# Delta-rule preparation: which engine multiplies the queries with the keys

## The diff under test

The elementwise products of keys with queries (index 1 of `prod`) become three instructions of GpSimd for each chunk, of 384, 256 and 128 elements per partition. VectorE's three instructions keep only the products of keys with keys and shrink from 768, 512 and 256 elements to 384, 256 and 128. A new semaphore, `crossed`, is waited for by TensorE ahead of the second and third thirds of the products; VectorE no longer waits for the queries.

```diff
@@ tensor
                         def products(c, thirds):
                             pe.wait_ge(prod_ready, c + 1)
                             after(pe, h_ready, c)
+                            if thirds != (0,):
+                                pe.wait_ge(crossed, c + 1)
@@ gpsimd
+                    @block.gpsimd
+                    def _(pool):
+
+                        for c in range(NC):
+                            pool.wait_ge(k_ready, c + 1)
+                            pool.wait_ge(q_ready, c + 1)
+                            after(pool, h_ready, c - 1)
+                            for st, (lo, hi) in enumerate(ST):
+                                last = pool.tensor_tensor(
+                                    prod[:, c % 2, 1, lo:hi, :], kq[:, c, 1, st + 1:SUB, :],
+                                    kq[:, c, 0, st:st + 1, :].broadcast_to((P, hi - lo, NQ)), ALU.mult)
+                            last.then_inc(crossed, 1)
@@ vector, keys(c)
                             dve.wait_ge(k_ready, c + 1)
-                            dve.wait_ge(q_ready, c + 1)
                             after(dve, h_ready, c - 1)
                             for st, (lo, hi) in enumerate(ST):
                                 last = dve.tensor_tensor(
-                                    prod[:, c % 2, :, lo:hi, :], kq[:, c, :, st + 1:SUB, :],
-                                    kq[:, c, 0:1, st:st + 1, :].broadcast_to((P, 2, hi - lo, NQ)), ALU.mult)
+                                    prod[:, c % 2, 0, lo:hi, :], kq[:, c, 0, st + 1:SUB, :],
+                                    kq[:, c, 0, st:st + 1, :].broadcast_to((P, hi - lo, NQ)), ALU.mult)
                             last.then_inc(prod_ready, 1)
```

More of the change, by code:

```diff
@@ L1442, in build @@
                 (k_full, k_sq, n_full, rooted, v_full, u_ready, q_full, q_ready, k_ready, w_ready, prod_ready, pp_full,
-                 g_ready, h_ready, solved, chain, invt_ready, invw_ready, i_full, inv_ready) = (
+                 g_ready, h_ready, solved, chain, invt_ready, invw_ready, i_full, inv_ready, crossed) = (
                     sem(n) for n in ("k_full k_sq n_full rooted v_full u_ready q_full q_ready k_ready w_ready "
                                      "prod_ready pp_full g_ready h_ready solved chain2 invt_ready invw_ready i_full "
-                                     "inv_ready").split())
+                                     "inv_ready crossed").split())
                 def after(engine, signal, count):
```

## The computation

```python
k = k / jnp.maximum(jnp.linalg.norm(k, axis=-1, keepdims=True), 1e-12)
...
def out_step(M, xs):
    qt, kt, vt = xs
    yt = jnp.einsum('bhnde,bhne->bhnd', M, qt)
    Mk = jnp.einsum('bhnde,bhne->bhnd', M, kt)
    kouter = kt[..., None, :]
    M = M - alpha * (Mk[..., None] * kouter) + beta * (vt[..., None] * kouter)
    return (M, yt)
```

## Where the time went without the edit

| | |
|---|---|
| median of three executions | 1277.82 us (1275.15 to 1282.51) |
| profiled execution | 1275.75 us, its span 1274.0 us |
| TensorE busy | 1066.6 us (84%) |
| VectorE busy | 1048.4 us (82%) |
| ScalarE busy | 816.0 us (64%) |
| GpSimd busy | 224.7 us (18%) |
| preparation stage of the delta rule | about 762 to 837 us from the span's start |
| VectorE in the stretch 794 to 815 us | 20.32 us busy of 21 |
| TensorE in the same stretch | 19.60 us busy of 21 |
| GpSimd in the same stretch | 0.00 us |

### Its profile

The page is one execution under the profiler, slowest core; times in us unless marked ns, Lnnn a source line. Parts: engine busy times, 40 slices in busy tenths (PEclk is TensorE's granted clock), DMA queues, the critical chain, the costliest instruction groups (busy, mean ns, idle before and its releaser), DMA issues. The chain is left out here.

```text
span 1274.0 us, 20094 instructions
## 1 busy us (share of the span) xinstructions
PE 1066.6 (84%) x6555; PEld 809.8 (64%) x6555; DVE 1048.4 (82%) x2876; ACT 816.0 (64%) x1541; POOL 224.7 (18%) x549
## 2 busy tenths in 40 slices
PE   3699999996876999999999959879888888456786
PEld 2355555554755778888888835468777777344565
DVE  6588888886566698778777766969999999979996
ACT  3477777775576989999999967644444444126341
POOL 1266666653221000000000000000000000002330
PEclk9999999998699999999999989989999999778897
DMA  3151111100000132111121100000000000000000
GB/s 116 57 178 54 54 50 56 53 8 1 1 1 1 50 112 75 42 50 49 43 69 50 34 9 1 1 1 1 1 1 1 1 1 1 1 18 1 17 25 25
DMA packets 36056, 41.69 MB, mean 33 GB/s; under 512 B 3008, under 2 KB 25264, under 8 KB 35952
## 3 DMA queue, kind: packets, MB, share of 16 engines
q1 hardware_dynamic: 35952, 40.41, 10.2%
HBM read 33.40 MB, written 7.00 MB: 32 GB/s over the span
## 5 line engine op out<-in xcount | busy, mean ns | idle before, releaser
L1209 DVE TENSOR_TENSOR ffn_hl<-ffn_hid,ffn_hh 128x512 fp32r<-128x512 f32 x256 | 173.4, 689 | 83.8 <-ACT ffn_hh L1150 81.6
L1142 ACT ACTIVATE ffn_hid<-bank,ffn_b1T 128x512 f32<-128x512 f32 x256 | 176.1, 688 | 32.5 <-PE bank L1048 25.5
L1732 ACT ACTIVATE delta_kwq<-bank 128x512 f32<-128x512 f32 x192 | 107.1, 604 | 121.7 <-DVE delta_corr L1762 82.7
L2041 POOL TENSOR_TENSOR fp_hid<-fp_silu,fp_up 128x352 f32<-128x352 f32 x32 | 34.5, 1097 | 808.3 <-ACT fp_up L1970 756.2
L1150 ACT ACTIVATE ffn_hh<-ffn_hid 128x512 fp32r<-128x512 f32 x256 | 161.9, 632 | 8.2
L673 ACT ACTIVATE att_prob<-bank 128x384 f32<-128x384 f32 x256 | 111.7, 488 | 61.7 <-PE bank L503 59.6
L777 DVE TENSOR_REDUCE att_mx<-bank 128x6 f32<-128x768 f32 x128 | 121.8, 953 | 23.6 <-PE bank L489 23.5
L1679 PE MATMUL bank<-delta_kq,delta_sel 128*128 128x256 f32 x512 | 116.2, 381 | 0.0
L738 POOL TENSOR_SCALAR_AFFINE_SELECT att_prob<-att_prob 128x256 f32<-128x256 f32 x256 | 100.2, 408 | 71.2 <-ACT att_prob L673 71.1
L1046 PE MATMUL bank<-ffn_xh,ffn_w1h 128*128 128x512 f32 x256 | 106.0, 414 | 0.0
L1679 PEld LDWEIGHTS bank<-delta_kq,delta_sel 128*128 128x128 f32 x512 | 96.2, 190 | 12.5
(11 more groups left out here) (242 smaller groups left out, 2408.2 us busy)
## 6 DMA issues: line engine op xcount, KB each, us to landing
ffnw_w1n<-gates SPq DMA_DIRECT2D x64, 256.0 KB, 3.2
att_stack<-att_halves SPq DMA_DIRECT2D x64, 128.0 KB, 2.6
att_halves<-att_xs SPq DMA_DIRECT2D x16, 256.0 KB, 2.2
x<-in_L_attn_x SPq DMA_DIRECT2D x4, 512.0 KB, 6.4
ffnw_w2n<-in_L_ffn_w SPq DMA_DIRECT2D x1, 2048.0 KB
out_x<-x SPq DMA_DIRECT2D x8, 256.0 KB, 2.2
fp4w<-ffnw_w2n SPq DMA_DIRECT2D x1, 560.0 KB, 3.1
const<-in_const SPq DMA_DIRECT2D x1, 400.0 KB
```

The lines of the kernel that those rows point to most:

```text
L1142: act.activation(hid[:, n % 4, :], bank[n % 4][:, :], ACT.Gelu_apprx_tanh, bias=b1T[:, n:n + 1]).then_inc(hid_ready, 1)
L1209: dve.tensor_tensor(hl[:, n % 4, :], hid[:, n % 4, :], hh[:, n % 4, :].bitcast(F32), ALU.subtract).then_inc(hl_ready, 1)
L1732: act.activation(to[:, e:e + 2], bank[RING[m % EARLY]][:, :].rearrange("p (e m b) -> p e m b", e=2, b=B), ACT.Identity).then_inc(spread_in, 1)
```

## Timing with the edit

The edit hardly moved the run time (+0.48%).

| | before | after |
|---|---|---|
| median of 20 executions each | 1281.08 us | 1286.49 us |
| ratio to before, 95% interval | | 1.0048 [1.0031, 1.0064] |
| span of the profiled execution | 1274.0 us | 1284.7 us |
| scaling of the third chunk's keys to the recurrence's first VectorE instruction | 52.33 us | 57.06 us |

A forecast was written before the change was run, and what follows sets the result against it. VectorE was taken to bound the stage from the third chunk on; 0.8 us saved against 1.5 to 2.2 us of waiting a chunk made six chunks 4 to 8 us longer, taken as +4.7 us: 1282.5 us, range 1275.5 to 1288.

The forecast's parts named there:

- The collision: In the six later chunks, VectorE's two-input instructions wait for each of GpSimd's three multiplies: 1.5 to 2.2 us a chunk.
- VectorE bounds the stage: From the third chunk on VectorE has next to no idle time, 7.40 us a chunk; changes in the first two are worth nothing.
- The saving: VectorE's multiplies handle 768 fewer elements per partition and chunk at 1.06 ns each: 0.8 us a chunk, 4.9 us in six.
- their latency is hidden: TensorE reads GpSimd's products several microseconds later, so the time GpSimd takes to deliver them costs nothing; no size given.
- the lower end: Of 4 to 8 us longer for six chunks, +4.7 us, as some GpSimd time can fall beside instructions that don't collide.
- GpSimd's three multiplies: GpSimd's added work, 768 elements at 2.1 ns plus 0.2 us for each of three instructions: 2.2 us a chunk.

The follow-up runs named there:

- the saving alone: Against the changed kernel, the products of queries with keys left out, GpSimd zeroing their place once at the stage's start: 1274.64 us, ratio 0.9958 to before.
- the collision alone: The complete kernel before, with GpSimd's three multiplies added, writing a tile of their own that nothing reads: 1290.74 us, ratio 1.0084 to before.

## Afterwards

### Why the prediction was right, and where it was off

The main cause of the slowdown is that GpSimd's multiplies and VectorE's two-input multiplies took turns instead of running side by side. In each of the six chunks in which VectorE sets the pace, the shortened multiplies save 0.80 us and the three waits for GpSimd cost 0.80 + 0.53 + 0.25 = 1.58 us. With the saving alone, GpSimd idle, the chunk took 6.60 us; before 7.40 us; after the change 8.20 us; with GpSimd's multiplies added to the unchanged work of VectorE 8.99 us. The collision so costs 1.60 us with the short multiplies and 1.59 us with the long ones.

- That VectorE bounds the stage from the third chunk on, and that a change in the first two is worth nothing: both held. The distances between the multiplies of the first three chunks, 5.15 and 6.43 us, are the same in both traces, while the six later chunks gave the stretch its 4.73 us.
- The saving, reckoned at 0.8 us a chunk from 1.06 ns an element: measured 0.80 us, 4.81 us in the stretch, when GpSimd only set the place of the products to zero at the stage's start. At 6.60 us a chunk VectorE still waited for no other engine, so all of it came; TensorE was then busy throughout as well.
- That TensorE needs GpSimd's products only later, so that their latency is hidden: it held. In the changed kernel no engine was idle for GpSimd in this stage; the products of the chunk that GpSimd ended at 803.30 us were first needed by TensorE at 809.73 us.
- The collision, carried over from another instruction in the last stage, one with two SBUF inputs that took 1.88 us instead of 1.22 us behind a GpSimd multiply: it holds for the plain multiply too. Put at 1.5 to 2.2 us a chunk, it was 1.58 us. The predicted 4.7 us for the six chunks met 4.73 us.
- The reason given for leaning to the lower end was wrong: some of GpSimd's time was to fall beside instructions that don't collide. In the six chunks that count none did; the first two of its multiplies each held up a multiply of VectorE, and the third held up the solve's first instruction, a multiply too. The cost is at the lower end because a waiting VectorE instruction loses less than the span of the GpSimd one: 0.80 us of 1.37 us shown for 384 elements, of which some 0.5 us is GpSimd's own waiting for VectorE's first multiply (from 800.60 us to that multiply's end at about 801.1 us). That the 4.7 us met the 4.73 us so closely, inside a forecast of 4 to 8 us, is therefore in part luck.
- GpSimd's three multiplies were put at 2.2 us a chunk; the profile shows 2.70 us, its waits among them.
- The predicted time, 1282.5 us, was 4 us under the measured 1286.49 us. Most of that is the base: it was the median of three executions of before, 1277.82 us, and 20 executions gave 1281.08 us. The predicted difference of 4.7 us lies within the measured 4.0 to 8.2 us. Whether the further 1.4 us, from the stretch's 4.73 us to the ratio's 6.1 us, is more than noise is not settled: from the recurrence's first instruction on VectorE to its first product passed 9.6 us in the profiled execution before and 10.85 us after, but 10.3 to 10.7 us with the saving alone, with memsets in place of the multiplies and with the collision alone, whether the stage was shorter or longer.
- The chance given to a slowdown of over 0.5% was 0.35, to one within it 0.61; it fell just within, at 0.48%, and the interval of 0.31 to 0.64% leaves open on which side of 0.5% it lies.

The Trainium skill (SBUF — State Buffer, SBUF: two separate sides) states that VectorE and GpSimd share one pair of SBUF ports as an exclusive lock that is kept for a whole instruction. That is what the turns look like here: when VectorE's first multiply was made 400 ns longer, GpSimd's first grew by 399 ns.

### What to carry to other kernels

Before work is moved from a saturated VectorE to an idle GpSimd, ask what VectorE runs at the same moment. Where those instructions read two SBUF tiles, moved work isn't taken off VectorE but handed back as waiting at GpSimd's slower rate: here an element saved 1.04 ns and cost 2.06 ns. Work that GpSimd did in VectorE's idle time, as in the first two chunks, was free. That VectorE's neighbour has only one input is not enough by itself, as the last stage of the kernel before shows. VectorE's instructions without GpSimd:

```profile
1145.92 1.22 DVE L1859 TENSOR_REDUCE fp_qmax<-fp_xn 128x64 f32<-128x1024 f32 x1
1147.17 0.20 DVE L1860 TENSOR_SCALAR fp_qmax<-fp_qmax 128x64 f32<-128x64 f32 x1
...
1149.25 0.69 DVE L1867 TENSOR_SCALAR fp_qp<-fp_qx 128x1024 int32<-128x1024 int32 x1
```

The same lines with GpSimd multiplying:

```profile
1157.23 1.31 DVE L1867 TENSOR_SCALAR fp_qp<-fp_qx 128x1024 int32<-128x1024 int32 x1
...
1162.96 1.22 DVE L1859 TENSOR_REDUCE fp_qmax<-fp_xn 128x64 f32<-128x1024 f32 x1
1163.05 1.83 POOL L2041 TENSOR_TENSOR fp_hid<-fp_silu,fp_up 128x352 f32<-128x352 f32 x2 [3.72 <-ACT fp_up L1970]
1164.22 0.71 DVE L1860 TENSOR_SCALAR fp_qmax<-fp_qmax 128x64 f32<-128x64 f32 x1
```

GpSimd multiplies from 1156.97 to 1157.99 us and from 1163.05 to 1164.88 us. The reduction kept its 1.22 us beside it, but the two `TENSOR_SCALAR`, which have one input each, took 0.71 us instead of 0.20 us and 1.31 us instead of 0.69 us. So look in the trace at the very operation that will be the neighbour. An idle share of an engine on the page says nothing about this.

### What the runs showed of the hardware

- VectorE's wait goes with the elements of the GpSimd instruction: 0.80, 0.53 and 0.25 us for 384, 256 and 128, which is 2.09, 2.05 and 2.0 ns each, without a fixed part that could be seen. When VectorE's own multiply had 512 elements instead of 256, its wait for GpSimd's 384 elements was 0.80 us all the same. The Trainium skill (GPSIMD Engine Reference, Elementwise — side-by-side cycle accounting) gives about 2.6 cycles an element for such an instruction at 1.2 GHz, an estimate of 2.2 ns; the measured 2.0 to 2.1 ns are a little under it.
- Durations of both engines in a profile contain their waiting for each other and show it nowhere as idle time. VectorE was 20.32 us busy of the 21 us from 794 us on before, and 20.38 us after, in the latter with three waits in each chunk. A mean that doesn't fit its size, like 1220 ns for 256 elements beside 558 ns for 384, is the sign to look for.
- GpSimd's memsets, put in place of its multiplies (418 ns for 384 elements), left VectorE's multiplies at 557, 419 and 284 ns, as with GpSimd idle.
